# A graph attention layer: semaphore increments moved from TensorE's matmuls to drains

## The edit

In the chunks of K and V, in every transpose of the edge phase and in the one-hot matmuls, the increment that was attached to the last matmul is attached to a drain that follows it. In the one-hot matmuls one drain behind two tiles adds 2 where each tile added 1.

```diff
-                done.then_inc(s_proj, 1)
+                if o < OA:
+                    done.then_inc(s_proj, 1)
+                else:
+                    pe.drain().then_inc(s_proj, 1)
...
                 for u, col in enumerate((ends[:, 0, P - 1:P], ends[:, 1, 0:1],
                                          anyc[:, c, 2 - 2 * m:3 - 2 * m], anyc[:, c, 3 - 2 * m:4 - 2 * m])):
-                    done = nc.tensor.transpose(bank[7][0:1, u * P:(u + 1) * P], col, ident[:])
-                done.then_inc(s_rowT, 1)
+                    nc.tensor.transpose(bank[7][0:1, u * P:(u + 1) * P], col, ident[:])
+                pe.drain().then_inc(s_rowT, 1)
...
-                nc.tensor.transpose(bank[7][:, 1:2], cbw[:, 1:P + 1], ident[0:1, 0:1]).then_inc(s_carT, 1)
+                nc.tensor.transpose(bank[7][:, 1:2], cbw[:, 1:P + 1], ident[0:1, 0:1])
+                pe.drain().then_inc(s_carT, 1)
...
-                    nc.tensor.transpose(bank[6][:, 0:P], sc[:, c % 2, :, :].rearrange("p h g -> p (h g)"), ident[:]
-                                        ).then_inc(s_ST, 1)
+                    nc.tensor.transpose(bank[6][:, 0:P], sc[:, c % 2, :, :].rearrange("p h g -> p (h g)"), ident[:])
+                    pe.drain().then_inc(s_ST, 1)
...
-                    nc.tensor.transpose(bank[6][:, P:2 * P], al[:], ident[:]).then_inc(s_aT, 1)
+                    nc.tensor.transpose(bank[6][:, P:2 * P], al[:], ident[:])
+                    pe.drain().then_inc(s_aT, 1)
...
                     for h in range(2):
-                        done = nc.tensor.matmul(bank[i][:, h * W:(h + 1) * W], ring[:, q % KS, i, h * P:(h + 1) * P],
-                                                oneh[:, q % 2, i, :], start=True, stop=True)
-                    done.then_inc(s_agg, 1)
+                        nc.tensor.matmul(bank[i][:, h * W:(h + 1) * W], ring[:, q % KS, i, h * P:(h + 1) * P],
+                                         oneh[:, q % 2, i, :], start=True, stop=True)
+                pe.drain().then_inc(s_agg, len(tiles))
```

## The program it belongs to

```python
# x (6250, 256), 100000 edges (src, dst sorted, relation 0..4), 4 heads of 64
Q = (einsum('nc,rch->rnh', x, Wq) + bq[:, None, :]).reshape(R, N, HEADS, OUT)
K = (einsum('nc,rch->rnh', x, Wk) + bk[:, None, :]).reshape(R, N, HEADS, OUT)
V = (einsum('nc,rch->rnh', x, Wv) + bv[:, None, :]).reshape(R, N, HEADS, OUT)
score = sum(Q[edge_type, dst] * K[edge_type, src], axis=-1) * scale
seg = dst * R + edge_type
m = segment_max(score, seg)
e = exp(score - m[seg])
alpha = e / segment_sum(e, seg)[seg]
out = segment_sum(V[edge_type, src] * alpha[..., None], dst)
x = layernorm(x + out.reshape(N, HD) + bias)
```

## Where the time went without the edit

| what | value |
|---|---|
| time, median of 3 | 2681.69 us (2678.99 to 2682.54) |
| the profiled execution | 2686.13 us, span 2684.2 us |
| busy: PE, DVE, ACT, POOL | 1699.8, 1677.9, 989.6, 1751.5 us |
| chain that ended last | POOL 41%, PE 28%, issue 22% |
| K and V chunks, VectorE's additions (L950) | 245, first at 348.5 us, last at 768.8 us |
| PE busy, 600 to 650 us | 50.00 of 50.00 us, granted clock 1.00 |
| weight load of these chunks (L557) | 0.19 us each |
| DMA share, 600 to 650 us | 1.03, 366 GB/s |
| store of a tile of K and V, issue to landing | 7.6 us |
| PE and POOL busy, 1000 to 1500 us | 245.38 and 385.13 of 500 us, granted clock 0.60 |

### Profiler output for the unedited kernel

The page is one execution under the profiler, slowest core; times in us unless marked ns, Lnnn a source line. Parts: engine busy times, 40 slices in busy tenths (PEclk is TensorE's granted clock), DMA queues, the critical chain, the costliest instruction groups (busy, mean ns, idle before and its releaser), DMA issues.

```text
span 2684.2 us, 25796 instructions
## 1 busy us (share of the span) xinstructions
PE 1699.8 (63%) x6003; PEld 1155.0 (43%) x6003; DVE 1677.9 (63%) x3077; ACT 989.6 (37%) x3902; POOL 1751.5 (65%) x1794
## 2 busy tenths in 40 slices
PE   7999999999940444544454454545445545544589
PEld 3444444444410444444444444444444444444455
DVE  8888244444426666666666666666666666666566
ACT  2233410000000554554455554555554444444511
POOL 1000457777767777777777777777777777777145
PEclk9999999999975565665655655665566666556655
DMA  6333779999988666666666666666666666666123
GB/s 187 108 120 125 240 262 363 364 363 364 363 298 285 191 190 188 192 191 190 189 191 191 192 191 184 192 190 191 192 195 194 192 190 192 192 192 188 47 77 100
DMA packets 285618, 553.26 MB, mean 206 GB/s; under 512 B 43605, under 2 KB 167719, under 8 KB 285466
## 3 DMA queue, kind: packets, MB, share of 16 engines
q0 software_dynamic: 106496, 327.26, 40.6%
q1 hardware_dynamic: 142836, 156.41, 17.5%
q10 hardware_dynamic: 36134, 67.94, 7.2%
HBM read 397.78 MB, written 153.65 MB: 205 GB/s over the span
## 4 chain that ended last, share of the span: by engine, by line
POOL 41%; PE 28%; issue 22%; DVE 5%; DMA 3%; ACT 1%; SPq 0%; DVEq 0%; POOLq 0%; ACTq 0%
POOL region L386 29%; PE sums L557 20%; POOL region L391 12%; DVE region L839 3%; DMA region<-q_tab,qidx 2%; PE sums L661 2%; PE sums L659 2%; ACT region L776 1%; PE sums L618 1%; PE sums L554 1%; DMA q_pre<-region 1%; PE bank L508 0%; POOL region L369 0%; DVE region L971 0%; DMA region<-in_dst 0%
## 5 line engine op out<-in xcount | busy, mean ns | idle before, releaser
L618 PE MATMUL sums<-region 128*128 128x130 f32 x3328 | 777.2, 418 | 758.5 <-DVE region L1037 618.5
L618 PEld LDWEIGHTS sums<-region 128*128 128x128 f32 x3328 | 714.1, 320 | 814.0 <-issue 518.0
L386 POOL DMA_INDIRECT region<-kv_tab,kvidx x832 | 851.4, 1023 | 259.6 <-issue 251.0
L776 ACT ACTIVATE region<-region 128x64 f32<-128x64 f32 x3328 | 811.4, 333 | 1.0
L557 PE MATMUL sums<-region,acc 128*128 128x512 f32 (+2 forms) x1568 | 674.6, 578 | 0.8 <-DVE region L950 0.8
L369 POOL DMA_INDIRECT region<-q_tab,qidx x391 | 372.1, 952 | 414.7 <-DVE qidx L875 253.5
L391 POOL DMA_INDIRECT region<-q_tab,qidx x441 | 447.8, 1016 | 134.5 <-issue 134.5
L971 DVE TENSOR_TENSOR region<-region 128x1024 f32<-128x1024 f32 x208 | 254.6, 1224 | 394.3 <-DMA region<-q_tab,qidx 377.0
L1033 DVE TENSOR_TENSOR acc<-acc,sums 128x256 f32 x832 | 348.4, 419 | 145.5 <-DVE acc L1033 123.7
L557 PEld LDWEIGHTS sums<-region,acc 128*128 128x128 f32 (+1 forms) x1568 | 285.9, 190 | 314.3 <-issue 303.6
L756 ACT COPY region<-bank 128x128 f32<-128x128 f32 x26 | 6.9, 266 | 1118.1 <-PE bank L598 1118.1
(11 more groups left out here) (175 smaller groups left out, 919.4 us busy)
## 6 DMA issues: line engine op xcount, KB each, us to landing
kv_tab<-region ACTq DMA_DIRECT2D x48, 1280.0 KB, 7.6
q_pre<-region SPq DMA_DIRECT2D x391, 128.0 KB, 5.1
region<-q_pre SPq DMA_DIRECT2D x391, 128.0 KB
q_tab<-region SPq DMA_DIRECT2D x48, 640.0 KB, 3.2
region<-q_tab,qidx POOLq DMA_INDIRECT x832, 3.7
region<-kv_tab,kvidx POOLq DMA_INDIRECT x832, 3.6
region<-in_x SPq DMA_DIRECT2D x96, 128.0 KB, 3.2
out<-region SPq DMA_DIRECT2D x48, 128.0 KB, 1.7
```

Source lines behind the costliest of these rows:

```text
L386: pool.indirect_dma_start(ring[:, s % KS, i, :], None, kv_tab, bass.IndirectOffsetOnAxis(ap=kvidx[:, t:t + 1], axis=0)).then_inc(s_got[s % ...
L618: done = nc.tensor.matmul(bank[i][:, h * W:(h + 1) * W], ring[:, q % KS, i, h * P:(h + 1) * P], oneh[:, q % 2, i, :], start=True, stop=True)
L776: done = nc.scalar.activation(ring[:, q % KS, i, h * D:(h + 1) * D], ring[:, q % KS, i, C + h * D:C + (h + 1) * D], ACT.Copy, scale=alT[:, ...
```

## Expected

TensorE bounds its projection work, but GpSimd's pre-gathers end the stage: 245 drains at 0.25 us make 61 us, about 27 us slack, edge phase 34 us later; 2682 + 34 + 1 = about 2717, predicted 2716 us, range 2686 to 2750.

## Timing with the edit

New time over old: 1.0221, so slower.

The change made the kernel slower: 2741.87 us (2736.11 to 2749.92) against 2682.5 us (2678.99 to 2686.34), a ratio of 1.0221 with a 95% interval of 1.0207 to 1.0235.

The account below looks back on a forecast made before the run.

Parts of the forecast that it names:

- the stage has slack, and that only the excess counts: K and V projection: stores done near 777 us, edge phase opens at 804.44, so about 27 us of added time is free.
- The price of a drain: K and V projection: weight load and fill become visible behind each of 245 chunks, 0.25 us each, 61 us in all.
- The way to the other side: K and V projection: drain under 0.11 us a chunk, all inside the slack, time stays 2682 us; within 0.2% had 0.19.
- the pre-gathers give way only above 0.3 us a chunk: End of projection: GpSimd's query pre-gathers wait for chunks, the last for chunk 224; delayed only if chunks grow over 0.3 us.
- The edge phase, forecast at 1 to 2 us: Edge phase: later increments take TensorE's and VectorE's idle time; only the last groups add 1 to 2 us.
- ScalarE's scaling sets the pace in the tail: Last groups of the edge phase: ScalarE's scaling sets the pace there, with 1 to 2 us added.

## Looking back

### Why the prediction was right in its direction and low in its size

**The main cause.** A drain behind each of the 245 chunks of K and V stops TensorE for 0.34 us a chunk: the period of the chunks grew from 1.72 to 2.06 us at the same full clock. That is 82 us (768.8 to 851.0 us) at the end of the projection, of which 28.6 us were slack, because before the change the next stage waited for the pre-gathers of the queries. The edge phase opens 53.65 us later, of 56.8 us that the profiled span grew by. With the drains in the projection alone the kernel was slower by a ratio of 1.0204 (54 us); with all of them by 1.0221 (59 us). With the increment left on the last matmul and a bare drain behind it the loss was 1.0215, so it is the stop of TensorE that costs, and not a late increment.

**The forecast that the stage has slack, and that only the excess counts: right.** It put the slack at 27 us. The last store let the edge phase open 7.1 us after the last addition began (851.01 to 858.09), so by the same distance the kernel before could have opened at 775.9 us instead of 804.44: 28.6 us. Two other kernels bear this out: with a drain behind every second chunk the last addition started 37.3 us later and the edge phase opened 8.8 us later; with two drains behind each chunk it was 100.0 and 71.4 us. Both differences are 28.6 us within 0.1 us.

**The price of a drain, estimated at 0.25 us a chunk: the step that was mis-sized.** It measured 0.34 us. The prediction named the parts (the array runs empty, and the next weight load comes into view), then took a round 0.25 us that is no sum of them. In the trace of the kernel before, at a restart in the tail, VectorE starts 0.31 us behind the time that four matmuls take, and a load in the projection takes 0.19 us. Together that is 0.50 us, and this would have missed by more: 2779 us, where 2742 us were measured. For the 0.31 us run to VectorE's start and hold the hop of the semaphore too, and part of the load stays hidden: the trace after has 0.23 us from the end of the stream to the next load and 0.11 us of load in view, by modelled ends. By 0.34 us the prediction's own sum would have been 83 less 27, or 56 us, and 1 for the edge phase, on 2682: 2739 us. By 0.25 us it was 34 us, a sum of 2717 us and a forecast of 2716 us. So the forecast loss was 34 us and the measured one 59 us; the time stayed in the range, near its top.

The Trainium skill, TensorE: Matmul & The Clock Gate, "Step-by-step: what each phase is for", says that the emptying of the array behind one matmul overlaps the filling for the next, and that the engine can pull a weight load ahead of matmuls in flight. The trace of the kernel before agrees: its loads start 0.43 us apart, across the chunks' borders too, so that nothing is idle between chunks. In the trace after, a load behind a drain starts 0.90 us after the end of the load before it, where without a drain it is 0.24 us. The Trainium skill, PSUM — Partial Sum Buffer, "Engine vs sequencer instructions", tells writers to put the increment on the producing matmul and to use a drain for a barrier of its own, since it waits for the engine to be idle. The kernel with a bare drain behind each chunk agrees with that wait: the increment was on the matmul there, and the kernel lost the same 2%.

**The way to the other side, a drain under 0.11 us because the emptying overlaps the next load: it did not come about.** A drain behind a stream cost 0.34 us. Only a second drain in a row, with nothing in flight, stayed below 0.11 us: it added 0.073 us.

**That the pre-gathers give way only above 0.3 us a chunk: right.** At 0.34 us the last of them started at 809.3 us instead of 798.7, and they did not set the end of the stage; with a drain behind every second chunk (0.17 us a chunk) it started at 795.3 us.

**The edge phase, forecast at 1 to 2 us: small, as forecast, but not that small.** The profile after has 3.1 us more from its opening to the end; with drains in the edge phase alone the kernel lost 5 to 14 us by its interval. The gathers of GpSimd set the pace of the phase and went on in steps of 0.95 and 0.30 us; from the first to the last of them it took 1685.7 us, and 1686.2 us before. The later increments of the transposes were taken from VectorE's idle time. The page of the profile before and after has VectorE's scores (L971, then L976):

```profile
L971 DVE TENSOR_TENSOR region<-region 128x1024 f32<-128x1024 f32 x208 | 254.6, 1224 | 394.3 <-DMA region<-q_tab,qidx 377.0
```

```profile
L976 DVE TENSOR_TENSOR region<-region 128x1024 f32<-128x1024 f32 x208 | 254.3, 1222 | 359.8 <-DMA region<-q_tab,qidx 343.8
```

The list of groups has its scan of the carries (L983, then L988), before and after:

```profile
L983 DVE TENSOR_TENSOR_SCAN region<-region 1x128 f32<-1x128 f32 x52 | 21.2, 408 | 4.9 <-ACT region L735 4.2
```

```profile
L988 DVE TENSOR_TENSOR_SCAN region<-region 1x128 f32<-1x128 f32 x52 | 21.6, 416 | 22.5 <-ACT region L740 22.2
```

The idle time before the scan grew by 17.6 us and that before the scores, nearly all of it a wait for gathered rows, shrank by 34.5 us: in this phase the drains' delays, this one among them, replace waiting that was there anyway. What the prediction missed is the tail behind the last gather, where nothing hides them. From the last gather to the transposes of the records it took 67.0 us before and 70.7 us after. Most of this can be the paired increment and not the drain: in one trace with the pairs and no drain anywhere the stretch took 70.8 us. But the median time of that kernel did not move clear of the noise (ratio 1.0004, 0.9991 to 1.0017), so how the loss divides stays open. The prediction said that ScalarE's scaling sets the pace in the tail. Before the change it did in the last groups (3.83 us a group against 3.36 us for TensorE and VectorE at full clock). After it the two take the same, 3.83 and 3.82 us, and a delay that TensorE and VectorE gather at half clock is no longer made up.

### What to carry to other kernels

A drain in a stream of matmuls costs the emptying and the refill each time; here that is 0.34 us, a fifth of a chunk of four 512-column matmul records, and it costs this much even where the consumer is released by the matmul. So put the increment on the matmul wherever TensorE is the limit. The parts that a trace gives for a stop (here 0.31 us of start and end with the hop to the consumer, and 0.19 us of load) need not add up to its price: 0.50 us was too much and a round 0.25 us too little. Where the sum hangs on it, take the range between them. Before multiplying, look for what else the next stage waits for: here the first 28.6 us were free.

### What the hardware showed that was not expected

- The busy time of TensorE scarcely showed the stall: 48.07 of 50 us, while the count of matmul records in the same 50 us fell from 118 to 98. For a stage full of short stops, count instructions or take the consumer's period.
- With drains in the edge phase the granted clock of TensorE was lower. Over the whole span it was 0.689 to 0.694 in the five executions with the edge phase's drains alone, and 0.698 to 0.712 in 21 executions of the kernel before; with paired increments and no drain it was 0.699 to 0.709. Why is not shown. Single stretches vary: of four stretches of 400 us the kernel before had 0.59 to 0.61 and the one with the edge phase's drains 0.56 to 0.58, but the one with a drain behind every second chunk, and none in the edge phase, had 0.57 in two.
- TensorE's busy time in the edge phase rose, in 1000 to 1500 us from 245.38 us before to 268.53 us after for the same 1063 matmul records, though its weight loads kept their sum (218.81 and 219.74 us). The rise goes with the drains and not with the clock: from 900 to 1300 us, both at 0.57, 856 records took 199.92 us with no drain in the edge phase and 215.56 us with them; the ends behind these times are modelled. GpSimd is the limit there, and its gathers took no longer.
- Two drains in a row are not free: the second one added 0.073 us a chunk with an array already empty.
